# Next block's keys between sums and output, shared experts partly behind the expert loops, expert weights split in two loops

### What does this kernel compute?

```python
x = L0_attn_hidden_states                                   # (4, 512, 256)
x = x + 0.5 * _L0_ffn_ref(_layernorm(x), ...)               # 32 experts, inner 96, top 4
x = x + _L0_attn_ref(_layernorm(x), ...)                    # linear attention, 16 heads
x = x + 0.5 * _L0_ffn_ref(_layernorm(x), ...)
x = x + 0.5 * _L1_ffn_ref(_layernorm(x), ...)               # 8 experts, inner 176, top 2, plus shared (352)
x = x + _L1_attn_ref(_layernorm(x), ...)                    # S4D convolution over the first axis
x = x + 0.5 * _L1_ffn_ref(_layernorm(x), ...)

# attention: qp = elu(q) + 1, kp = elu(k) + 1
kv = einsum('bhsd,bhse->bhde', kp, v)
z = einsum('bhsd,bhd->bhs', qp, kp.sum(axis=2))[..., None]
out = (einsum('bhsd,bhde->bhse', qp, kv) / (z + EPS)) @ o_w.T + o_b
# second feed-forward: shared experts for every token, routed ones for two of eight
shared_out = silu(xf @ shared_wg.T) * (xf @ shared_wu.T) @ shared_wd.T
routed_out = (topk_w[..., None] * picked).sum(axis=1)
```

### What does the change do?

In attention the key and value buffers become two deep, and the next block is transposed and its keys and values projected between the sums and the output of a block. Of the shared experts of stage 3, two blocks stay ahead of the loop and two go behind it; of those of stage 5 the first goes between hand-out and loop and three behind it, where the additions of results go between their steps. The convolution gets a second pair of PSUM banks and another order of blocks. The weights' pieces are 18 ahead of the first loop, 20 in it (the last 14 experts of stage 0, and the projections and shared experts), and 16 (the experts of the last two feed-forwards) in the second loop. `weigh` is cut into steps, one in each unit towards the end of a loop. The ring of gathered rows has 10 places and not 8, `xn` two buffers and not one; to make room, attention's tiles lie where the later experts' weights go. The head's order of normalising, choosing and splitting changes too.

```diff
-PCE = 424
-NPCE = -(-(EX_AT + EXPERTS[1] * W1COLS) // PCE)
+PIECES = [(n * 640, 640) for n in range(EX_AT // 640)] + [(EX_AT + n * 608, 608) for n in range(16)]
+NEARLY = EXPERTS[0] + EX_AT // 640
+NSPLIT = EXPERTS[0] + len(PIECES)
...
-HEADW = 20
+HEADW = 18
...
-RING = 8
+RING = 10
...
-        xn = sb("xn", [P, TPB, HID], F32)
+        xn = sb("xn", [P, 2, TPB, HID], F32)
...
+        S4_Y = (y_ps, gu_ps)
...
+        SHARED_BEFORE = {3: 2, 5: 5}
+        WEIGH_AT = (22, 4)
+        LOOP_SPLITS = (range(HEADW, NEARLY), range(NEARLY, NSPLIT), (), ())
...
@@ TensorE's stream @@
-            for b in range(NBLK):
+            for b in range(NBLK - 1):
                 sums(b)
+                turn_block(1, b + 1, chosen(2, b - 2) if b > 1 else turned(1, b))
                 ratios(b)
+                project_kv(b + 1, (0, 1))
                 turn_ratios(b, (0, 1, 2, 3))
+                project_kv(b + 1, (2, 3))
+                output(b)
                 if b > 0:
-                    turn_block(2, b - 1, turned(1, 1) if b == 1 else chosen(2, b - 2))
-                output(b)
-                if b < NBLK - 1:
-                    turn_block(1, b + 1, turned(1, 0) if b == 0 else turned(2, b - 1))
+                    turn_block(2, b - 1, turned(1, b + 1))
+                project_q(b + 1)
                 if b > 0:
-                    logits(2, b - 1, turned(1, b + 1) if b < NBLK - 1 else None)
+                    logits(2, b - 1)
                     ranks(2, b - 1)
-                if b < NBLK - 1:
-                    project_kv(b + 1, (0, 1, 2, 3))
-                    project_q(b + 1)
+            sums(NBLK - 1)
+            turn_block(2, NBLK - 2, chosen(2, NBLK - 3))
+            ratios(NBLK - 1)
+            logits(2, NBLK - 2)
+            turn_ratios(NBLK - 1, (0, 1, 2, 3))
+            output(NBLK - 1)
+            ranks(2, NBLK - 2)
...
-            turn_block(3, 0)
             for b in range(NBLK):
+                turn_block(3, b, chosen(3, b - 1) if b > 0 else None)
                 logits(3, b)
                 ranks(3, b)
-                if b < NBLK - 1:
+                if b < SHARED_BEFORE[3]:
                     shared_block(3, b)
-                    turn_block(3, b + 1, chosen(3, b))
             hand_out(3)
-            shared_block(3, NBLK - 1)
             page_loop(3)
+            for b in range(SHARED_BEFORE[3], NBLK):
+                shared_block(3, b)
 
             turn_block(4, 0)
             s4_block(0)
             turn_block(4, 1, turned(4, 0))
+            s4_block(1)
             for b in range(NBLK):
-                if b < NBLK - 1:
-                    s4_block(b + 1)
                 turn_block(5, b, turned(4, 1) if b == 0 else chosen(5, b - 1))
                 if b + 2 < NBLK:
                     turn_block(4, b + 2, turned(5, b))
                 logits(5, b, turned(4, b + 2) if b + 2 < NBLK else None)
                 ranks(5, b)
-                if b < NBLK - 1:
-                    shared_block(5, b)
+                if b + 2 < NBLK:
+                    s4_block(b + 2)
             hand_out(5)
-            shared_block(5, NBLK - 1)
+            shared_block(5, 0)
             page_loop(5)
+            for b in range(1, NBLK):
+                shared_block(5, b)
...
@@ VectorE's page loop @@
-                    if f == 0 and HEADW + u < EXPERTS[0] + NPCE:
-                        split_lo(HEADW + u)
+                    if u < len(LOOP_SPLITS[f]):
+                        split_lo(LOOP_SPLITS[f][u])
+                    if u >= WEIGH_AT[kind]:
+                        weigh(ph, u - WEIGH_AT[kind])
                 results(last_u)
-                weigh(ph)
...
@@ VectorE's stream: attention @@
-            for b in range(NBLK):
+            for b in range(NBLK - 1):
                 sums(b)
...
+                turned_lo(1, b + 1)
+                ratios(b)
+                kv_done(b + 1, (0, 1))
+                if b + 2 < NBLK:
+                    combine(0, b + 2, 4, 10)
+                kv_done(b + 1, (2, 3))
+                if b + 2 < NBLK:
+                    combine(0, b + 2, 10, 16)
+                    normalise(1, b + 2)
                 v.wait_ge(o_ps_done, b + 1)
                 add_y(b, 1.0, x_done[1])
...
@@ VectorE's stream: behind the third and the fourth loop @@
+            def first_blocks(j):
+                combine(3, j // 2, 4 * (j % 2), 4 * (j % 2) + 4)
+                if j % 2 == 1:
+                    normalise(4, j // 2)
+
+            shared_block(3, 2)
+            shared_block(3, 3, first_blocks)
...
             place(5)
-            shared_block(5, NBLK - 1)
+            shared_block(5, 0)
             page_loop(5)
-            for b in range(NBLK):
-                combine(5, b)
+            v.wait_ge(sh_added, 5)
+            combine(5, 0)
+            for b in range(1, NBLK):
+
+                def results_of_block(j):
+                    combine(5, b, 2 * j, 2 * j + 2)
+
+                shared_block(5, b, results_of_block)
```

More of the change, by code:

```diff
@@ L258, in build @@
         xn_done = sem("xn_done")
-        rows_done = sem("rows_done")
+        rows_done = [sem(f"rows_done{s}") for s in range(2)]
         xT_ps = sem("xT_ps")
@@ L384, in route_no, with rows_before @@
             return 4 * FFN[ph] + b
[L386 to L391, removed]
+        def rows_before(i, par):
+            return sum(1 for j in range(i) if LN_ORDER[j][0] in FFN and j % 2 == par)
+        SHARED_BEFORE = {3: 2, 5: 5}
+        WEIGH_AT = (22, 4)
+        LOOP_SPLITS = (range(HEADW, NEARLY), range(NEARLY, NSPLIT), (), ())
         class Chain:
@@ L873, in split_hi @@
                 else:
-                    m = n - EXPERTS[0]
-                    o = late_hi[:, m * PCE:(m + 1) * PCE]
-                    a.activation(o, stage[:, n % NSTAGE, 0:PCE], ACT.Copy, scale=WS).then_inc(w_hi_done, 1)
+                    first, w = PIECES[n - EXPERTS[0]]
+                    o = late_hi[:, first:first + w]
+                    a.activation(o, stage[:, n % NSTAGE, 0:w], ACT.Copy, scale=WS).then_inc(w_hi_done, 1)
             def page_loop(ph):
@@ L988, in _, with split_head @@
             a.activation(S["sh"], S["ang"], ACT.Sin, scale=0.5).then_inc(par_act, 1)
+            def split_head(first, end):
+                for n in range(first, end):
+                    split_hi(n)
             scale_block(0, 0)
+            split_hi(0)
             turned_block(0, 0)
-            for b in range(NBLK):
[L992 to L1001, removed]
+            scale_block(0, 1)
+            split_hi(1)
+            turned_block(0, 1)
+            scale_block(0, 2)
+            route_exp(0, 0)
+            split_head(2, 6)
+            turned_block(0, 2)
+            scale_block(0, 3)
+            route_exp(0, 1)
+            split_head(6, 10)
+            turned_block(0, 3)
+            route_exp(0, 2)
+            split_head(10, 14)
+            route_exp(0, 3)
+            split_head(14, HEADW)
             token_pages(0)
@@ L1025, in _ @@
             page_loop(2)
-            scale_block(3, 0)
             for b in range(NBLK):
+                scale_block(3, b)
                 turned_block(3, b)
                 route_exp(3, b)
-                if b < NBLK - 1:
+                if b < SHARED_BEFORE[3]:
                     shared_block(3, b)
-                    scale_block(3, b + 1)
             token_pages(3)
-            shared_block(3, NBLK - 1)
             page_loop(3)
+            for b in range(SHARED_BEFORE[3], NBLK):
+                shared_block(3, b)
             scale_block(4, 0)
@@ L1369, in _, with split_head @@
             v.wait_ge(dve_init, 1)
+            def split_head(first, end):
+                for n in range(first, end):
+                    split_lo(n)
             normalise(0, 0)
-            for b in range(NBLK):
-                split_lo(5 * b)
-                split_lo(5 * b + 1)
-                if b < NBLK - 1:
-                    normalise(0, b + 1)
-                split_lo(5 * b + 2)
-                choose(0, b)
-                split_lo(5 * b + 3)
-                if b == NBLK - 1:
-                    count_pages(0)
-                first_keys(0, b)
-                split_lo(5 * b + 4)
+            normalise(0, 1)
+            split_head(0, 2)
+            normalise(0, 2)
+            choose(0, 0)
+            split_head(2, 4)
+            first_keys(0, 0)
+            normalise(0, 3)
+            split_head(4, 6)
+            choose(0, 1)
+            split_head(6, 9)
+            first_keys(0, 1)
+            split_head(9, 10)
+            choose(0, 2)
+            split_head(10, 13)
+            first_keys(0, 2)
+            split_head(13, 14)
+            choose(0, 3)
+            split_lo(14)
+            count_pages(0)
+            first_keys(0, 3)
+            split_head(15, HEADW)
             place(0)
@@ L1389, in _ @@
             page_loop(0)
+            for s in range(2):
+                for t in range(TPB):
```

(110 more changed lines are left out.)

276 lines of the change are left out of this document (128 added, 148 removed), and 2 rows, old and new, of the table LN_ORDER.

### What does the profiler show before the change?

The page is one execution under the profiler, slowest core; times in us unless marked ns, Lnnn a source line. Parts: engine busy times, 40 slices in busy tenths (PEclk is TensorE's granted clock), DMA queues, the critical chain, the costliest instruction groups (busy, mean ns, idle before and its releaser), DMA issues. The chain is left out here.

```text
span 1252.5 us, 18995 instructions
## 1 busy us (share of the span) xinstructions
PE 789.6 (63%) x5716; PEld 541.1 (43%) x5716; DVE 674.1 (54%) x1932; ACT 472.1 (38%) x1052; POOL 519.9 (42%) x622
## 2 busy tenths in 40 slices
PE   3236988752778584698873366489934656589930
PEld 2234766530444443586652133256613334356620
DVE  2476866464553436565536556645555443655543
ACT  4335766421333232454531233434412332434410
POOL 1275766417542100576633764233546100133236
PEclk9999999885767685699986588699975778699975
DMA  5423988933220000376682332124322100123325
GB/s 193 130 83 113 291 245 228 164 104 99 70 63 26 30 18 17 89 206 187 158 129 86 111 97 68 41 82 110 90 75 85 34 1 18 36 82 108 94 73 158
DMA packets 79453, 128.13 MB, mean 102 GB/s; under 512 B 11712, under 2 KB 59264, under 8 KB 79360
## 3 DMA queue, kind: packets, MB, share of 16 engines
q0 software_dynamic: 22176, 60.58, 20.6%
q1 hardware_dynamic: 57184, 66.34, 16.0%
HBM read 81.00 MB, written 45.88 MB: 101 GB/s over the span
## 5 line engine op out<-in xcount | busy, mean ns | idle before, releaser
L1593 POOL DMA_INDIRECT ring<-rows_dram,x_idx x270 | 258.3, 957 | 304.9 <-PE xt_ps L533 152.3
L1593 POOL DMA_INDIRECT ring<-ytab_dram,y_idx x192 | 188.0, 979 | 184.9 <-DMA ytab_dram<-work 100.8
L440 PE MATMUL xt_ps<-ident,xn 128*128 128x128 f32 x192 | 43.6, 369 | 174.1 <-ACT xn L827 107.6
L1228 DVE TENSOR_TENSOR work<-xt_ps,work 128x512 f16<-128x512 f32 (+1 forms) x174 | 99.2, 571 | 45.8 <-ACT work L887 45.6
L1586 POOL TENSOR_TENSOR rstd<-ve,mhalf 128x4 f32<-128x4 f32 x24 | 26.5, 1103 | 220.5 <-DVE ve L1078 220.3
L1237 DVE SCALAR_TENSOR_TENSOR work<-gu_ps,work 128x192 f32<-128x192 f32 (+1 forms) x174 | 60.6, 348 | 103.8 <-ACT work L895 103.8
L560 PE MATMUL gu_ps<-w_hi,work 128*128 (+1 forms) x384 | 99.2, 258 | 27.0 <-DVE work L1228 23.3
L1287 DVE SCALAR_TENSOR_TENSOR x<-ring,wk,x 128x256 f32<-128x256 f32 x192 | 84.6, 481 | 57.5 <-DMA ring<-ytab_dram,y_idx 57.3
L440 PEld LDWEIGHTS xt_ps<-ident,xn 128*128 128x128 f32 x192 | 29.5, 188 | 184.8 <-ACT xn L827 100.4
L895 ACT ACTIVATE work<-gu_ps 128x192 f32<-128x192 f32 (+1 forms) x174 | 56.4, 324 | 136.9 <-PE gu_ps L562 136.9
L533 PE MATMUL xt_ps<-ident,ring 128*128 128x128 f32 x540 | 94.5, 285 | 17.6 <-DMA ring<-rows_dram,x_idx 14.8
(11 more groups left out here) (271 smaller groups left out, 1981.6 us busy)
## 6 DMA issues: line engine op xcount, KB each, us to landing
ytab_dram<-work SPq DMA_DIRECT2D x96, 256.0 KB
work<-w_dram SPq DMA_DIRECT2D x32, 320.0 KB
ytab_dram<-work SPq DMA_DIRECT2D x78, 128.0 KB
rows_dram<-xn SPq DMA_DIRECT2D x16, 512.0 KB, 3.0
work<-late_dram SPq DMA_DIRECT2D x32, 212.0 KB
ring<-rows_dram,x_idx POOLq DMA_INDIRECT x270, 3.8
ring<-ytab_dram,y_idx POOLq DMA_INDIRECT x192, 2.8
x<-x_dram SPq DMA_DIRECT2D x4, 512.0 KB, 6.6
```

The lines of the kernel that those rows point to most:

```text
L440: last = pe.transpose(xt_ps[0][:, o:o + P], xn[:, 2 * h + t, hc * P:(hc + 1) * P], ident[:, :])
L1228: v.tensor_tensor(xu_lo_t[:, u % 2, 0:n * HID], xt_ps[u % 2][:, 0:n * HID], xu_hi_t[:, u % 2, 0:n * HID], ALU.subtract).then_inc(xu_lo, 1)
L1593: pool.indirect_dma_start(ring[:, n % RING, :], None, table, bass.IndirectOffsetOnAxis(idx, 0)).then_inc(landed[n % RING], 16)
```

### What were the times without the change?

| | before |
|---|---|
| median of 3 runs | 1253.69 us (1252.49 to 1255.78) |
| the profiled execution, its own time | 1254.37 us |
| its span in the profile | 1252.5 us |
| TensorE matmuls busy | 789.6 us (63%) |
| VectorE busy | 674.1 us (54%) |
| ScalarE busy | 472.1 us (38%) |
| GpSimd busy | 519.9 us (42%) |
| mean granted TensorE clock | 0.832 of full speed |

### What happened to the run time?

Change in run time: -6.3%.

The changed kernel took 1175.84 us (median of 4 runs, 1172.84 to 1178.26) beside 1254.14 us before (1252.49 to 1255.78). The ratio is 0.9372, with a 95% interval from 0.935 to 0.9395: 78 us less. The forecast was 1177 us. The whole came out within 2 us of it; most of its terms did not, and the sum held because their misses cancelled.

The account below looks back on a forecast made before the run. The prediction took a chain handing over between engines, not one engine, as the bound; its terms, -15 - 33 + 9 - 48 + 16 - 4 - 2 = -77 us, led from 1253.7 to about 1177 us, range 1152 to 1200.

Parts of the forecast that it names:

- three blocks leave the chain: Last stage, ahead of the fourth loop: three shared-expert blocks leave the chain of waits at 16 us each, -48 us.
- a lower clock: Last stage: TensorE, with less work between the loops, is granted less than 0.74; part of the way to a slower kernel.
- They return in the tail: Behind the last loop: VectorE adds block 0, then three shared blocks at 15 us and the store, 64 us for 48, +16 us.
- slow case: Whole kernel: returned shared blocks cost 30 us each and attention gains nothing, ending near 1262 us; chance of slower 0.03.
- gaps close: Attention: the next block's keys fill TensorE's idle gaps in three of four blocks, 5 us a block, -15 us.
- two shared blocks leave: Stage 3, ahead of the third loop: the block behind the hand-out and block 2 leave, -33 us.
- Behind the third loop: Both stage 3 blocks return where TensorE is idle, but VectorE runs block 2 before the first result is added, +9 us.
- two fewer splits: Head and loops: the loops trade splits of weights and the head gets two fewer, -2 us.
- The routing weights: Page loops: the weights' bookkeeping taken into the loops uncovers little, because the gathers run beside it, -4 us.

### Why the total was right and most of its terms were not

The cause of the measured 78 us is three reorderings, each put back alone in the changed kernel: with the shared experts and the stages around them as before it took 37 us more, with attention's order as before 29 us, with the head's order as before 16 us. Together these are 82 us, so they overlap little. The work stayed the same (5716 matmul records); less of it stands on the chains ahead of, between and behind the loops. The parts that were not run alone (the weights' pieces in two loops, ten places for gathered rows, the convolution's second pair of banks) have no share that these numbers can show. Within the first 37 us nearly all comes from stage 5: its stretch lost 55.3 us and the tail took 18.0. In stage 3 the traces give 19.8 us ahead of the loop and take 20.7 behind it.

**The shared experts of stage 5 (forecast: three blocks leave the chain, -48 us): right.** The kernel before, with these three blocks left out, took 52 us less, 17 a block. In the changed kernel the stretch fell by 55.3 us by the trace and in that one by 51.2, so the convolution's new order and banks gave at most some 4 us more. The forecast feared that TensorE, with less work there, would be granted a lower clock. It was (0.66 for 0.75), and the gain stayed.

**They return in the tail (forecast: +16 us): right.** The tail went from 49.4 to 67.4 us. VectorE's timeline of the changed kernel shows the first result of block 0 and the additions of the three shared blocks:

```profile
1114.22 0.49 DVE L1331 SCALAR_TENSOR_TENSOR x<-ring,wk,x 128x256 f32<-128x256 f32 x1 [5.25 <-DMA ring<-ytab_dram,y_idx]
...
1141.35 1.29 DVE L1340 SCALAR_TENSOR_TENSOR x<-y_ps,x 128x512 f32<-128x512 f32 x2 [1.58 <-PE y_ps L427]
...
1156.72 1.29 DVE L1340 SCALAR_TENSOR_TENSOR x<-y_ps,x 128x512 f32<-128x512 f32 x2 [1.58 <-PE y_ps L427]
...
1172.08 1.29 DVE L1340 SCALAR_TENSOR_TENSOR x<-y_ps,x 128x512 f32<-128x512 f32 x2 [1.58 <-PE y_ps L427]
```

TensorE's timeline beside it shows the first matmul of the first block's down projection:

```profile
1130.36 0.37 PE L425 MATMUL y_ps<-late_hi,w_lo 128*128 128x256 f16 x1 [15.79 <-DVE w_lo L1360]
```

VectorE adds block 0 first, as its gathers land, and TensorE waits 15.79 us for it. Its down projection begins 21.4 us after the loop, where the forecast had 16 us: it had read them from the start of a gather and not from its landing. After that a block takes 15.37 us (1156.72 less 1141.35), for the 15 that were assumed. The forecast's slow case, 30 us for each returned block, did not come. (Its total of 1262 us comes out if 14 us are added for each of the five blocks. The sum holds only 25 us for the five together; with five times 30 us in that place it would give 1317.)

**Attention (forecast: gaps close, -15 us): right for the idle time, nothing for the busy time.** It gave 29 us. The forecast counted idle time only, and of that 14 us went (66.9 to 52.8 us in the stretch from the first transposes to the hand-out): the waits ahead of the ratios and their transposes fell from 21.4 to 3.5 us, and those ahead of the transposes of normalised blocks grew by some 10. The other 16 us are busy time: the same 653 matmul records took 140.6 us at a granted clock of 0.70 before and 124.3 us at 0.78 after. Two of TensorE's groups in that stretch, one of the three products of the key and value projections and the output, in the kernel before and in the changed one (count, busy us, mean ns of one, idle us ahead of it; over 303.3 to 510.8 us and 287.0 to 464.1 us of the traces):

```profile
L414 PE MATMUL gu_ps<-late_hi,work 128*128 128x512 f16 x32 | 15.1, 471 | 0.0
L722 PE MATMUL y_ps<-o_w,work 128*128 128x256 f32 x64 | 24.1, 512 | 0.0
...
L425 PE MATMUL gu_ps<-late_hi,late_lo 128*128 128x512 f16 x32 | 12.8, 400 | 0.0
L739 PE MATMUL y_ps<-late_lo 128*128 128x256 f32 x64 | 21.6, 468 | 0.0
```

All three products of these projections went from 44.7 to 38.0 us, the choice's logits from 12.7 to 9.2, the transposes of the ratios from 9.9 to 6.9 and the output from 24.1 to 21.6, while the sums took more (7.8 to 10.3). So the largest share of the 16 us stands in the projections, and the output holds only 2.5 of it (6 beside the changed kernel with attention's old order, where it took 27.6).

The clock has two levels here, 1.2 and 2.4 GHz: windows of 2 us read 0.50 or 1.00 except where it changes. In block 1 of the old order it was at 1.00 until a wait of 3.10 us ahead of the ratios, and then at 0.50 for some 16 us, through the ratios, their transposes and half of the output. In block 1 of the new order it was at 0.50 for some 7 us. The projections of the next block stand right behind the ratios there, and during them it was back at 1.00 and stayed there through the transposes and the output. The Trainium skill, TensorE: Matmul & The Clock Gate, "Part 1: The HAM clock gate", says that the throttled state is the default and that activity releases it, and its table has two states, idle at 1.2 GHz and busy at 2.4 GHz. The traces agree: 0.50 in the 32.7 us behind the first loop in which TensorE stood still, 0.98 in that loop.

A clock that is held up gives nothing by itself. Attention in its old order, with 14 useless matmuls a block in the two gaps, kept the clock at 1.00 through the ratios of all four blocks (without them it was so in three), lost it behind them, and took 1204 us beside 1206, which is no difference that can be told. Between the last of these matmuls and the output TensorE did only short transposes, for 7.6 us in block 1. Projections ahead of the output are no full account either: block 3 has none in any of these kernels, and its output ran at the high level in the kernel before and at the low one in the changed kernel. So the 16 us are shown as busy time that went with the order, but what exactly keeps the clock up is left open.

**Stage 3 (forecast: two shared blocks leave, -33 us): 13 us too much.** It gave 19.8. The last block, between hand-out and loop, gave 14.8 us from the last block's transposes to the loop, and not 16.5 (half of the 33): TensorE now waits 3.08 us for the loop's first rows, whose gathers the block had hidden. Block 2 gave 8.8 us in the period of its block, as the next block's results were not gathered in time:

```profile
724.80 0.19 PE L506 MATMUL misc<-m,half 128*128 128x32 f16 x1
733.14 1.12 PE L451 MATMUL xt_ps<-ident,xn 128*128 128x128 f32 x4 [8.15 <-ACT xn L849]
```

These are TensorE's rows of the changed kernel: 8.15 us idle until the next block is normalised. The rest, 4 us, went to blocks that kept their shared experts: the period of block 1 grew from 27.5 to 30.1 us and the first transposes come 1.5 us later, with other cuts of the additions and six gathers, not four, queued ahead of the block's normalisation. With everything behind the second loop put back, blocks 0 to 2 take 27.0 to 27.4 us each, and with only block 2 put back 28.8 to 30.7. So the loss belongs to the new order behind that loop; which line of it is not shown. With block 2 put back ahead of its loop the changed kernel took 6 us more (13.4 us ahead, 6.9 back behind), so moving it was right, by little. Moving the last block alone was not run.

**Behind the third loop (forecast: +9 us): 12 us too little.** From the loop's end to the next stage's first transposes it is 40.2 us, for 19.5. The forecast let only one of the two returned blocks delay the next stage, and put too little on it. Both do, as TensorE transposes the next stage only behind both. With one block put back ahead of the loop this stretch takes 33.2 us, so the first block costs 13.7 us there and the second 7.0. The clock is not the reason (0.94 of full speed). TensorE is busy for 25.45 us of the 40.2 and waits for VectorE for much of the rest; the last and longest wait is ahead of the second block's last down projection:

```profile
894.68 0.39 PE L425 MATMUL y_ps<-late_hi,w_lo 128*128 128x256 f16 x1 [5.88 <-DVE w_lo L1360]
```

VectorE makes this operand (w_lo) at 893.94 us, behind the additions of the results of blocks 0 and 1, which come at the pace of the gathers. GpSimd had stood still for 8.25 us in between, after ten gathers, until VectorE had added block 0's results and taken their statistics, which its stream holds behind the first shared block.

**The head and the loops (forecast: two fewer splits, -2 us): the step that was passed over.** The head's order gave 14 us in the trace, and 16 us when it was put back alone. In the old order VectorE waited 4.13 us in three of the four blocks for ScalarE's half of a split, which stands behind the next block's normalising on ScalarE; with blocks normalised ahead, the last choice of experts comes at 58.2 us and not at 74.1. With 18 pieces and the old order the first loop began at 106.4 us, so the two fewer pieces themselves gave nothing. The diff showed this order, the forecast read from it only the number of pieces. The loops gave 3.5 us back: the third and fourth grew by 3.6 and 3.2 us. With the routing weights behind the loops they were 1.9 and 1.7 us shorter, which is hardly more than they differ between the runs; the rest is unexplained.

**The routing weights (forecast: -4 us): not settled.** Put back behind the loops they cost 4 us by the ratios to the kernel before, with intervals that overlap, and 1 us behind each of the first three loops in the traces. Behind the first loop a gather of results still starts every 1.25 us, VectorE catches up with them, and they set the end.

Added up: the forecast saw 13 us too much gain in stage 3, 12 us too little loss behind the third loop and 2 in the tail, and 4 us for the routing weights that the stretches hold only in part; it lacked 14 us of gain in attention, 8 in head and loops together, 7 in stage 5. The misses cancelled, which was luck, and the closeness of 1177 to 1176 us says nothing for the single terms.

### What carries over to other kernels?

Work that one engine does alone on a chain between engines is worth its full length when it moves to where that engine was idle (17 us a block here), less what it had hidden (8 us of gathers for one block) and less what the new place makes wait (21 us where two blocks came before the next stage's first instruction, 18 us for three blocks in the tail). In one stage of this kernel that came to nothing, in the other to 37 us. Sum the busy time of an engine over a stage as well as its gaps: on TensorE the same matmuls took 16 us less in the new order, at a granted clock of 0.78 and not 0.70. Go through a diff stage by stage, and put a term beside each reordered stream, also in the stage that the change's title doesn't name: the head gave 16 us of 78.

### What was not expected of the hardware?

With 14 extra matmuls in each of attention's four blocks, in its old order, in gaps of up to 3.1 and 2.6 us, the stretch took 209.0 us for 208.3 while its mean granted clock rose from 0.70 to 0.74: the full clock was granted to the fillers and ratios, and was gone again for the output matmuls (0.58 in block 1), which take 2.07 us for four in place of 1.13. The clock fell there though TensorE had stood still for no more than 1.4 us at a time since before the fillers; what it did last were short transposes. A higher mean clock over a stage is no gain by itself.
